# Gated delta stage of a two-layer block: four engines' instructions in another order, and clears and weight loads moved into the opening

## The chip, the core and the metric

The kernel runs on one core of a Trainium2 chip, as one launch. Its engines each run a queue of their own in order: TensorE (PE in the profile, with its weight loads as PEld), VectorE (DVE), ScalarE (ACT), GpSimd (POOL) and SyncE (SP), which here only issues DMAs. They meet at semaphores alone. The metric is the time of one execution on the device in microseconds (us), the median of the runs; lower is better.

## The reference, cut to what matters

Two layers on an input of 2 batches, 1024 tokens, 256 channels, all float32. Layer 0 is the part that counts here: layer norm and modulation, then a gated delta rule with 16 key heads and 32 value heads of size 128, then a feed-forward part; layer 1 is an attention and a routed feed-forward part.

```python
mod = silu(c) @ wmod                      # sa, ca, ga, sb, cb, gb per layer
ga = (2 * (ga >= 0) - 1) * maximum(abs(ga), 0.25)      # gb likewise
h = layernorm(x) * (1 + ca) + sa
q, k, v, z = h @ W_qkvz ; q, k, v = silu(causal_conv4(q, k, v))
q, k = l2norm(q), l2norm(k)               # two value heads to a key head
# in chunks of tokens, G = cumsum(g):
M = strict(beta * exp(G_t - G_s) * k k^T) ; A = incl(scale * exp(G_t - G_s) * q k^T)
Tinv = (I + M)^-1
u = Tinv (beta v - beta e^G k S) ; o = A u + scale e^G q S
S = e^{G_end} S + (e^{G_end - G} k)^T u
y += (rmsnorm(o * silu(z)) * norm_weight) @ W_out
x = x + ga * y
```

## The kernel before

**Stages.** An opening (0 to about 71 us: layer norm, modulation vectors, the gates' sign and size, the decay sums), the delta stage (about 73 to 2797 us), then a feed-forward stage, attention and the last feed-forward stage.

**The delta stage.** It takes 128 turns, one for each pair of a key head (16) and a chunk of 128 tokens (8). A turn carries both batches and both value heads of the key head (M = 4 tiles side by side). The order on each engine is written out by hand in one function `body(i, p, live)` per engine; in turn `i` it works on step `i`, finishes step `i - 1` and puts out step `i - 2`. The first four turns and the last four are written out, and a loop holds two turns (p = 0, then p = 1), 61 times. Below, an even turn is one with p = 0, an odd turn one with p = 1. A turn begins on TensorE with `keys_tokens` (L613).

**The inverse.** (I + M)^-1 is grown by doubling: blocks of 2 from M (`first_level`, DVE), then levels 1 to 4 in compact form, then a pair and a half level. Each level l is a chain over three engines:

- TensorE `turn_blocks(l - 1)` (L663) turns the grown blocks, DVE `blocks_t` (L1106) copies them out as `t_cmp`;
- TensorE `level_block(l)` (L671) multiplies M by the blocks, DVE `join_block(l)` (L1111) puts the result into `z_neg`;
- TensorE `grow_block(l)` (L679) multiplies both, ScalarE `grown_compact(l)` (L924, `r_cmp`) and `grown_blocks(l)` (L932, `r_blk` or `r_inv`) copy the product out for the next level.

Levels 1 to 3 of step i stand in turn i; level 4, the pair (`level_pair` L690, `join_pair` L1120, `grow_pair` L699) and the half (L708 to L722) of step i - 1 stand in the next turn.

**What lies between on TensorE**: two projections of the four tiles q, k, v0, v1 for two chunks (`project_a` and `project_b`, L593, into banks 0 and 1, copied out by ScalarE `raw_copy`, L856), the z projection in two halves (`project_z`, L645), the values' turn (`turn_v`, L654, four transposes), state products (L627, L635), `updates` (L731), `attend` (L748), `state_update` (L739), `turn_output` (L756) and `project_output` (L768).

**What lies between on the others.** DVE runs the convolution, eight tap products a turn: ops 0 and 1 are `tensor_scalar` (L1052), ops 2 to 7 `scalar_tensor_tensor` with two inputs in SBUF (L1055). It also runs `query_rows` (L1143, `qs`), `key_products` (L1077), `mix` (L1086, `m_neg`), `residues` (L1134), `weights_t` (L1094, `a_t`), `outputs` (L1162, `o`), `states` (L1152) and `add_output` (L1176, `y_res`). ScalarE runs `distances` and `decays` (L868, L873), `square_sums` (L886), `value_rows` (L896), `gated_sums` (L975, four squares with sums) and more. GpSimd runs `scales` (L1275 to L1286: `beta_r` and others, from the square sums), `gate_outputs` (L1292, `gated`), `row_differences` (L1266), `output_norms` (L1297, L1299) and `scale_outputs` (L1305, `scaled`).

**Before the first turn** SyncE loads the first head's weights, DVE clears and fills tiles (the largest clear is `y`, 4096 words a partition), and ScalarE waits for that (`dve_init`) ahead of its first copy.

Of the kernel before, what the change touches and what calls it, by code (L numbers as in the profile page):

```python
# [59 lines left out]

def opening_phase(nc, A, sh, sem):

    with ExitStack() as ctx:
# [32 lines left out]
        ld_wmod = [sem(f"op_ldwmod{k}") for k in range(2)]  # L96
        (c_e, c_s, c_r, consts, near_ps, near, rest_ps, rest, one, gps, sgn, gset) = (
# [21 lines left out]
        def _(sp):  # L119
# [20 lines left out]
            sp.wait_ge(mid_out, 16)  # L140

        @block.vector
        def _(dve):
# [30 lines left out]
            def gate_part(n):  # L174
# [6 lines left out]
                dve.tensor_copy(mag[q][:], gate_ps[n][:]).then_inc(sgn, 1)  # L181
                dve.wait_ge(sgn, 4 * n + 2)
                dve.scalar_tensor_tensor(mag[q][:], mag[q][:], -1.0, mag[q][:], ALU.mult, ALU.max).then_inc(sgn, 1)
                dve.wait_ge(sgn, 4 * n + 3)
                dve.tensor_scalar(mag[q][:], mag[q][:], 0.25, None, ALU.max).then_inc(sgn, 1)
                dve.wait_ge(sgn, 4 * n + 4)
# [22 lines left out]
            for n in range(4):  # L209
                gate_part(n)  # L210
# [35 lines left out]
            rest_mods()  # L246
            dve.wait_ge(cum, 1)
# [12 lines left out]
            dve.wait_ge(gset, 4)  # L260
# [4 lines left out]
        def _(pool):  # L265
            pool.wait_ge(consts, 5)
            for p in range(LN_PAIRS):
# [10 lines left out]
                pool.tensor_tensor(shift[q][:], shift[q][:], rstd[q][:], ALU.mult).then_inc(sft, 1)  # L278

        @block.tensor  # L280
        def _(pe):
# [59 lines left out]
            pe.wait_ge(gset, 4)  # L341
# [10 lines left out]
        def _(act):  # L352
# [29 lines left out]
            for s in range(LN_PAIRS + 3):  # L382
# [4 lines left out]
                if live(s, 3):  # L387
                    keep_ba(s - 3)
            act.wait_ge(ba_sb, LN_PAIRS)
# [12 lines left out]
def delta_phase(nc, A, sh, sem):  # L402

    with ExitStack() as ctx:
# [4 lines left out]
        w_qkv = sb("w_qkv", [P, KT, QKV])  # L409
        w_z = sb("w_z", [P, KT, RATIO * P])  # L410
        w_out = sb("w_out", [P, 2, RATIO * DIM])
        norm_w = sb("norm_w_sb", [P, 1])
# [3 lines left out]
        taps = [sb(f"taps{j}", [P, 2, 4]) for j in range(2)]  # L416
# [14 lines left out]
        z_neg = {l: sb(f"z_neg{l}", [P, M * P]) for l in COMPACT}  # L431
        r_inv = sb("r_inv", [P, M * P])
        z_pair = sb("z_pair", [P, 2, P])
# [5 lines left out]
        r_first = sb("r_first", [P, P])  # L439
        r_blk = sb("r_blk", [P, M * P])  # L440
# [146 lines left out]
        def _(pe):  # L587
# [194 lines left out]
            def body(i, p, live):  # L782
# [1857 lines left out]
```

## Time and profile before

| | us |
|---|---|
| median of 3 runs (3985.92 to 3988.38) | 3986.51 |
| profiled execution, its own time | 3991.06 |
| span of that execution | 3989.2 |
| TensorE busy | 3820.2 (96%) |
| DVE busy | 3248.4 (81%) |
| ScalarE busy | 3046.6 (76%) |
| GpSimd busy | 1036.9 (26%) |
| mean granted TensorE clock | 0.978 |

The span runs from the first to the last instruction. Busy time of an engine is the time in which one of its instructions ran. A row in order of time gives the start, the length and the instructions merged in it; brackets hold the idle time ahead of it and what ended it. Matmuls are pipelined: the length of a row reaches past the start of the next, so what a group costs TensorE is read from one start to the next.

### The profile page before, as it was taken

Reading aid. Unit: us, or ns where it says so; the run is one execution under the profiler, and the core shown is the slowest. Engines: PE = TensorE matmul, PEld = TensorE weight load, DVE = VectorE, ACT = ScalarE, POOL = GpSimd, SP = SyncE. Lnnn points to the kernel's source line nnn. Section 1 sums busy time; section 2 is a strip of 40 time slices with the busy share of each in tenths; the row PEclk is TensorE's granted clock in tenths of the full one; section 3 lists DMA queues with packets and bytes.
Section 4 is the critical chain, followed back from the end, with each engine's and each line's share of the span. In section 5 each row is a group of like instructions: output and inputs, shape, how many; then the busy total and the mean of one; then the engine's idle time right before and its main releaser. Section 6 shows DMA issues by size and latency. Waiting matters only on the chain. (4 is left out here: it accounts for less than half of the span.)

```text
span 3989.2 us, 93718 instructions
## 1 busy us (share of the span) xinstructions
PE 3820.2 (96%) x29128; PEld 2114.9 (53%) x29128; DVE 3248.4 (81%) x6996; ACT 3046.6 (76%) x9828; POOL 1036.9 (26%) x1653
## 2 busy tenths in 40 slices
PE   6999999999999999999999999998888999998999
PEld 5566666666666666566666666665712222222555
DVE  6888888888888888888888888887678999994332
ACT  3888888888888888888888888887546878787221
POOL 1233333333333333333333333332303000000221
PEclk8999999999999999999999999999979999999999
DMA  2111110111111111110111101110132122220000
GB/s 87 28 33 32 32 38 22 37 32 32 29 31 38 32 31 28 32 38 27 32 32 32 38 22 38 32 32 24 30 72 51 28 29 36 33 28 1 6 6 11
DMA packets 155745, 126.70 MB, mean 32 GB/s; under 512 B 61841, under 2 KB 131921, under 8 KB 155250
## 3 DMA queue, kind: packets, MB, share of 16 engines
q1 hardware_dynamic: 155634, 125.30, 12.9%
q8 instruction: 60, 0.98, 0.1%
q14 instruction: 51, 0.42, 0.0%
HBM read 83.39 MB, written 6.29 MB: 22 GB/s over the span
## 5 line engine op out<-in xcount | busy, mean ns | idle before, releaser
L2004 ACT ACTIVATE probs<-s_ps 128x512 f32<-128x512 f32 x1024 | 555.4, 600 | 200.0 <-PE s_ps L1936 176.2
L2071 DVE TENSOR_REDUCE row_max<-m_ps 128x1 f32<-128x1024 f32 x512 | 606.9, 1215 | 62.1 <-PE m_ps L1926 55.0
L1292 POOL TENSOR_TENSOR gated<-o,z_silu 128x512 f32<-128x512 f32 x128 | 162.3, 1268 | 1605.3 <-DVE o L1162 1591.8
L1055 DVE SCALAR_TENSOR_TENSOR conv<-raw,taps,conv 128x512 f32<-128x512 f32 x768 | 550.0, 744 | 0.0
L593 PE MATMUL bank<-h_res,w_qkv 128*128 (+1 forms) x1024 | 509.1, 620 | 11.5 <-DMA w_qkv<-in_L_attn_W_qkvz 9.1
L1111 DVE COPY_PREDICATED z_neg<-block_masks_sb,bank 128x512 f32<-128x512 int32 x512 | 373.5, 730 | 147.0 <-PE bank L671 137.1
L932 ACT ACTIVATE r_blk<-bank 32x128 f32<-32x128 f32 x1536 | 405.5, 264 | 13.4
L1936 PE MATMUL s_ps<-raw 75*128 75x512 bf16 x1024 | 316.4, 388 | 12.1 <-DMA raw<-max_part 7.9
L768 PE MATMUL bank<-w_out,o_t 128*128 (+1 forms) x1024 | 277.8, 394 | 0.8 <-ACT o_t L981 0.8
L645 PE MATMUL bank<-w_z,h_in 128*128 128x256 f32 x1024 | 278.1, 394 | 0.0
L1952 PE MATMUL pv_ps<-probs,v_unit 128*32 128x512 f32 x2048 | 275.2, 609 | 1.1 <-ACT probs L2004 0.7
L1936 PEld LDWEIGHTS s_ps<-raw 75*128 75x128 bf16 x1024 | 81.5, 97 | 343.6 <-ACT probs L2004 240.8
L593 PEld LDWEIGHTS bank<-h_res,w_qkv 128*128 128x128 f32 x1024 | 175.0, 190 | 155.2 <-issue 136.6
L679 PE MATMUL bank<-z_neg,t_cmp 128*32 128x128 f32 x4096 | 218.3, 285 | 28.5 <-DVE z_neg L1111 28.3
L1106 DVE COPY t_cmp<-bank 128x128 f32<-128x128 f32 x640 | 183.8, 287 | 65.5 <-PE bank L663 64.5
L671 PE MATMUL bank<-r_blk,m_cmp 128*32 128x128 f32 x4096 | 219.0, 285 | 14.4 <-ACT r_blk L918 11.0
L918 ACT ACTIVATE r_blk<-r_first 32x128 f32<-32x128 f32 x512 | 157.3, 307 | 63.0 <-DVE r_first L1101 58.5
L679 PEld LDWEIGHTS bank<-z_neg,t_cmp 128*32 128x32 f32 x4096 | 81.1, 108 | 230.5 <-DVE z_neg L1111 200.6
L645 PEld LDWEIGHTS bank<-w_z,h_in 128*128 128x128 f32 x1024 | 182.3, 198 | 38.8 <-issue 25.2
L862 ACT ACTIVATE conv_tanh<-conv 128x1024 f32<-128x1024 f32 x128 | 135.3, 1057 | 86.8 <-DVE conv L1055 86.8
L768 PEld LDWEIGHTS bank<-w_out,o_t 128*128 128x128 f32 x1024 | 175.3, 191 | 49.4 <-issue 25.0
L924 ACT ACTIVATE r_cmp<-bank 128x128 f32<-128x128 f32 x512 | 139.3, 272 | 76.1 <-PE bank L679 57.8
(293 smaller groups left out, 8673.8 us busy)
## 6 DMA issues: line engine op xcount, KB each, us to landing
h_in<-h_res SPq DMA_DIRECT2D x128, 256.0 KB
decay<-gate_sums SPq DMA_DIRECT2D x128, 256.0 KB, 3.4
raw<-qk_rows SPq DMA_DIRECT2D x288, 32.0 KB
w_qkv<-in_L_attn_W_qkvz SPq DMA_DIRECT2D x16, 512.0 KB
q_low<-qk_rows SPq DMA_DIRECT2D x240, 32.0 KB
w_z<-in_L_attn_W_qkvz SPq DMA_DIRECT2D x16, 256.0 KB
w_out<-in_L_attn_W_out SPq DMA_DIRECT2D x16, 256.0 KB
qk_rows<-qk_parts SPq DMA_DIRECT2D x16, 192.0 KB, 2.4
```

What stands on the lines that cost most here:

```text
L593: mm = pe.matmul(bank[ct % 2][:], w_qkv[:, k, ct * P:(ct + 1) * P], sh.h[:, k, bass.ds(c0 * (B * P), 2 * B * P)], start=(k == 0), stop=(k ...
L645: mm = pe.matmul(bank[2][:, b * 256:(b + 1) * 256], h_in[pn][:, k, b, :], w_z[:, k, :], start=(k == 0), stop=(k == KT - 1))
L671: mm = pe.matmul(bank[6][SB * m:SB * (m + 1), 0:P], m_cmp[:, SB * m:SB * (m + 1)], r_blk[:, cols(m)], start=True, stop=True)
L679: mm = pe.matmul(bank[7][SB * b:SB * (b + 1), 0:P], t_cmp[:, SB * b:SB * (b + 1)], z_neg[l][:, b * P:(b + 1) * P], start=True, stop=True)
L768: mm = pe.matmul(bank[3][:, b * 256:(b + 1) * 256], o_t[:, b * RATIO + r, :], w_out[:, bass.ds(kh % 2, 1), r * DIM:(r + 1) * DIM].rearrang ...
L932: ins = act.activation(dst[rows, :, rows], head_cols(bank[7][rows, 0:P]), ACT.Copy)
L1055: dve.scalar_tensor_tensor(conv[j][:, a], src, w, conv[j][:, a], ALU.mult, ALU.add).then_inc(dve_conv, 1)
L1111: dve.copy_predicated(z_neg[l][:].rearrange("p (b m c) -> p b m c", b=NB, m=M), sh.block_masks[:, l - 1].rearrange("p (m c) -> p m c", m=M ...
L1936: pe.matmul(ring(u, p, ("s", slot, h))[:], k_rows[p1][:, kc * P:(kc + 1) * P], q_rows[p1][:, hq, h, :], start=True, stop=True).then_inc(mm ...
L1952: mm = pe.matmul(pv_ps[32 * h:32 * h + 32, :], v_unit[buf][:, kc, :], probs[slot % 2][:, h, :], start=(kc == 0), stop=(kc == KC - 1))
L2004: act.activation(probs[slot % 2][:, h, :], ring(u, p, ("s", slot, h))[:], ACT.Exp, scale=float(HD) ** -0.5).then_inc(exp, 1)
L2071: dve.tensor_reduce(row_max[hq][:, t % 16:t % 16 + 1], m_ps[t % 2][:], AX.X, ALU.max).then_inc(red, 1)
```

## The change

It has three parts.

1. **Order in the delta stage.** On TensorE the values' turn stands ahead of `grow_block(4)`, `project_b` right behind it, then `turn_blocks(4)`, `level_pair`, `keys_state`, `grow_pair` and `project_z(0)`. On DVE `query_rows` stands ahead of `join_block(4)`, tap op 3 and `mix` ahead of `blocks_t(4)`, `residues` ahead of `copy_half`, `weights_t` behind `silu_values`. On ScalarE the `raw_copy` of bank 1 moves to the middle of the turn, that of bank 0 ahead of `grown_compact(2)`, `gated_sums` ahead of level 3's copies, `distances` behind `square_sums`, and level 4's blocks ahead of its compact copy. On GpSimd `scales` is written last in the turn, for step i instead of step i - 1 at the head of the next; taken round and round, its instructions keep the order they had.
2. **Clears and loads moved.** Tiles of the delta stage are allocated in the opening (`DeltaTiles`). Their clears (5912 words a partition in six memsets) run on GpSimd ahead of its layer-norm work, the fills on DVE in the opening, and the first head's weights are loaded from there.
3. **Gates.** DVE sets sign and size of the gates of layer 0 alone, in four instructions a part instead of five; those of layer 1 are copied raw by ScalarE and set by GpSimd in seven instructions on 1024 words a partition, in attention's unit 1.

TensorE, from level 4's first product (`level_block(4)`) to the half level's first transposes, before:

```order
L671 MATMUL bank<-r_blk,m_cmp 32x128 x4
L620 MATMUL bank<-qkv 128x256 x2
L679 MATMUL bank<-z_neg,t_cmp 32x128 x4
L645 MATMUL bank<-w_z,h_in 128x256 x2
L663 MATMUL bank<-masks_sb,r_cmp 128x128
L654 MATMUL bank<-masks_sb,qkv 128x128 x4
L690 MATMUL bank<-r_inv,m_neg 32x32 x8
L593 MATMUL bank<-h_res,w_qkv 128x512 x2
L699 MATMUL bank<-z_pair,t_cmp 32x128 x2
L627 MATMUL bank<-state,qkv 128x256 x2
L708 MATMUL bank<-masks_sb,r_inv 64x64 x4
```

The same stretch of the changed kernel (L718 is `level_block`, L701 `turn_v`, L726 `grow_block`, L640 `project`, L746 `grow_pair`, L692 `project_z`):

```order
L718 MATMUL bank<-r_blk,m_cmp 32x128 x4
L667 MATMUL bank<-qkv 128x256 x2
L701 MATMUL bank<-masks_sb,qkv 128x128 x4
L726 MATMUL bank<-z_neg,t_cmp 32x128 x4
L640 MATMUL bank<-h_res,w_qkv 128x512 x2
L710 MATMUL bank<-masks_sb,r_cmp 128x128
L737 MATMUL bank<-r_inv,m_neg 32x32 x8
L674 MATMUL bank<-state,qkv 128x256 x2
L746 MATMUL bank<-z_pair,t_cmp 32x128 x2
L692 MATMUL bank<-w_z,h_in 128x256 x2
L755 MATMUL bank<-masks_sb,r_inv 64x64 x4
```

The eleven groups are the same ones: four transposes moved ahead of level 4's second product, the projection of 512 columns moved from between the pair's two products to behind level 4, and the z projection moved behind the pair.

DVE, from the first tap product of a turn to the pair's join and what follows it, before:

```order
L1052 TENSOR_SCALAR conv<-raw,taps 128x512
L1106 COPY t_cmp<-bank 128x128
L1052 TENSOR_SCALAR conv<-raw,taps 128x512
L1111 COPY_PREDICATED z_neg<-block_masks_sb,bank 128x512
L1055 SCALAR_TENSOR_TENSOR conv<-raw,taps,conv 128x512
L1143 TENSOR_TENSOR qs<-bank,qs_scale 128x512
L1077 TENSOR_TENSOR kqk<-bank,masks_sb 128x512
L1106 COPY t_cmp<-bank 128x128
L1086 SCALAR_TENSOR_TENSOR m_neg<-decay,beta_r,kqk 128x128 x4
L1120 COPY_PREDICATED z_pair<-block_masks_sb,bank 128x128 x2
L1055 SCALAR_TENSOR_TENSOR conv<-raw,taps,conv 128x512 x2
```

The same stretch of the changed kernel (L1151 is `join_block`, L1183 `query_rows`, L1126 `mix`):

```order
L1092 TENSOR_SCALAR conv<-raw,taps 128x512
L1146 COPY t_cmp<-bank 128x128
L1092 TENSOR_SCALAR conv<-raw,taps 128x512
L1183 TENSOR_TENSOR qs<-bank,qs_scale 128x512
L1151 COPY_PREDICATED z_neg<-block_masks_sb,bank 128x512
L1095 SCALAR_TENSOR_TENSOR conv<-raw,taps,conv 128x512
L1117 TENSOR_TENSOR kqk<-bank,masks_sb 128x512
L1095 SCALAR_TENSOR_TENSOR conv<-raw,taps,conv 128x512
L1126 SCALAR_TENSOR_TENSOR m_neg<-decay,beta_r,kqk 128x128 x4
L1146 COPY t_cmp<-bank 128x128
L1160 COPY_PREDICATED z_pair<-block_masks_sb,bank 128x128 x2
L1095 SCALAR_TENSOR_TENSOR conv<-raw,taps,conv 128x512
```

The query rows moved ahead of level 4's join, and the mix and one tap product ahead of the copy of the turned blocks.

ScalarE, from `output_rows` at the end of a turn to the square sums of the next, before:

```order
L981 ACTIVATE o_t<-bank,norm_w_sb 128x512
L924 ACTIVATE r_cmp<-bank 128x128
L856 ACTIVATE raw<-bank 128x2x256
L932 ACTIVATE r_blk<-bank 32x4x32 x4
L856 ACTIVATE raw<-bank 128x2x256
L975 ACTIVATE gated_sq,o_norm<-gated 128x128 x4
L868 ACTIVATE decay<-decay 128x512
L924 ACTIVATE r_cmp<-bank 128x128
L932 ACTIVATE r_blk<-bank 32x4x32 x4
L886 ACTIVATE square,norms<-bank 128x128 x4
```

The same stretch of the changed kernel (L900 is `raw_copy`, L1019 `gated_sums`, L912 `distances`):

```order
L1025 ACTIVATE o_t<-bank,norm_w_sb 128x512
L900 ACTIVATE raw<-bank 128x2x256
L968 ACTIVATE r_cmp<-bank 128x128
L976 ACTIVATE r_blk<-bank 32x4x32 x4
L1019 ACTIVATE gated_sq,o_norm<-gated 128x128 x4
L968 ACTIVATE r_cmp<-bank 128x128
L976 ACTIVATE r_blk<-bank 32x4x32 x4
L930 ACTIVATE square,norms<-bank 128x128 x4
L912 ACTIVATE decay<-decay 128x512
```

One raw copy has left the stretch, and `distances` stands behind the square sums.

The diff, cut to the parts named (bodies of the loaders and declarations left out):

```diff
+    def clear(self, pool, sh, cleared):
+        for tile in (sh.raw[:, :, :, 0:3], self.r_blk[:], self.r_inv[:], self.z_pair[:], self.state[:], sh.y[:]):
+            pool.memset(tile, 0.0).then_inc(cleared, 1)
...
             sp.dma_start(sh.block_masks[:], A["block_masks"]).then_inc(ld_late, 16)
+            sh.delta.load(sp, A, ld_delta)
...
-            for n in range(4):
+            dve.wait_ge(ld_masks, 16)
+            sh.delta.identities(dve, sh, ones_in)
+            for n in range(2):
                 gate_part(n)
...
@@ delta stage, tensor
                 if live(1):
+                    turn_v(i - 1, q)
                     grow_block(4, i - 1)
+                if live(p - 2):
+                    project_b(i, p)
+                if live(1):
+                    turn_blocks(4, i - 1)
+                    level_pair(i - 1, q)
+                    keys_state(i - 1, q)
+                    grow_pair(i - 1)
                 if live(0):
                     project_z(i, p, 0)
...
-                    need(pe, dve_rhs, i - 1 + 1)
                     project_a(i, p)
@@ delta stage, scalar
-                    grown_compact(3, i - 1)
-                    grown_blocks(3, i - 1)
...
                     turned_half(i - 1)
+                if live(p - 2):
+                    raw_copy(pair(i, p), 2 * p + 1, pe_pb, i + 3, act_rb)
...
                 if live(1):
                     gated_sums(i - 1)
+                if live(0):
+                    grown_compact(3, i)
+                    grown_blocks(3, i)
@@ delta stage, vector
-            dve.memset(y[:], 0.0).then_inc(dve_init, 1)
...
                     silu_values(i, p)
+                    weights_t(i, p)
                 if live(1):
                     outputs(i - 1, q)
@@ delta stage, gpsimd
-                if live(1):
-                    scales(i - 1, q)
...
+                if live(0):
+                    scales(i, p)
@@ attention, gpsimd
+                if u == 1:
+                    sh.f1.gates(pool, sh)
```

## Rows read from the trace of the kernel before

**Rows 1.** Part 1 of the page: busy time and share of the span.

```profile
PE 3820.2 (96%) x29128; PEld 2114.9 (53%) x29128; DVE 3248.4 (81%) x6996; ACT 3046.6 (76%) x9828; POOL 1036.9 (26%) x1653
```

**Rows 2.** One stretch: PE, PEld, DVE, ACT, POOL busy (instructions); clock, DMA share, GB/s.

```profile
174.67:2709.03 2534.36, 2496.53 (x21905) 1545.59 (x21901) 2243.41 (x5204) 2192.45 (x7987) 835.61 (x1332) 1.00 0.11 32
```

**Rows 3.** Waits in that stretch: us in total, times, longest.

```profile
PE bank L679 <- DVE z_neg L1111: 21.5, 59, 0.4
...
DVE m_neg L1086 <- POOL beta_r L1283: 20.4, 60, 0.3
...
PE bank L671 <- ACT r_blk L918: 10.7, 60, 0.2
```

**Rows 4.** TensorE in order of time, an even and an odd turn: start, length.

```profile
1514.49 0.65 PE L613 MATMUL bank<-masks_sb,qkv 128*128 128x128 f32 x4
1514.98 0.33 PE L663 MATMUL bank<-masks_sb,r_cmp 128*128 128x128 f32 x1
...
1516.45 1.13 PE L620 MATMUL bank<-qkv 128*128 128x256 f32 x4
1517.95 0.42 PE L679 MATMUL bank<-z_neg,t_cmp 128*32 128x128 f32 x8 [0.37 <-DVE z_neg L1111]
...
1519.39 0.60 PE L654 MATMUL bank<-masks_sb,qkv 128*128 128x128 f32 x4
1519.92 0.29 PE L690 MATMUL bank<-r_inv,m_neg 32*32 32x32 f32 x16
...
1535.53 0.66 PE L613 MATMUL bank<-masks_sb,qkv 128*128 128x128 f32 x4
1536.13 0.33 PE L663 MATMUL bank<-masks_sb,r_cmp 128*128 128x128 f32 x1
...
1537.61 1.13 PE L620 MATMUL bank<-qkv 128*128 128x256 f32 x4
1538.67 0.43 PE L679 MATMUL bank<-z_neg,t_cmp 128*32 128x128 f32 x8
...
1556.43 0.33 PE L613 MATMUL bank<-masks_sb,qkv 128*128 128x128 f32 x1
```

**Rows 5.** DVE and GpSimd at the head of the same two turns.

```profile
1515.94 1.32 DVE L1052 TENSOR_SCALAR conv<-raw,taps 128x512 f32 x1
1515.94 1.04 POOL L1305 TENSOR_TENSOR scaled<-gated,o_rnorm 128x512 f32<-128x512 f32 x1
...
1517.18 0.72 DVE L1111 COPY_PREDICATED z_neg<-block_masks_sb,bank 128x512 f32<-128x512 int32 x1
...
1518.45 0.68 DVE L1143 TENSOR_TENSOR qs<-bank,qs_scale 128x512 f32<-128x512 f32 x1
...
1536.70 0.48 DVE L1052 TENSOR_SCALAR conv<-raw,taps 128x512 f32 x1
...
1538.69 0.60 POOL L1275 TENSOR_TENSOR rnorm<-norms,pw 128x4 f32<-128x4 f32 x1 [0.61 <-ACT square L886]
```

**Rows 6.** The output's chain at the end of the even turn.

```profile
1531.61 0.87 DVE L1162 SCALAR_TENSOR_TENSOR o<-bank,rnorm,qs 128x256 f32<-128x256 f32 x2
...
1532.56 1.27 POOL L1292 TENSOR_TENSOR gated<-o,z_silu 128x512 f32<-128x512 f32 x1 [13.09 <-DVE o L1162]
...
1534.13 0.30 ACT L975 ACTIVATE gated_sq<-gated 128x128 f32<-128x128 f32 x1
...
1535.47 0.20 POOL L1297 TENSOR_TENSOR o_rnorm<-o_norm,pw 128x4 f32<-128x4 f32 x1 [0.65 <-ACT gated_sq L975]
```

**Rows 7.** Opening and start of the delta stage, in order of time.

```profile
7.00 0.19 POOL L272 TENSOR_TENSOR ln_rstd<-ln_mv,pw 128x2 f32<-128x2 f32 x1 [6.54 <-DVE ln_mv L155]
...
73.11 0.08 DVE L1178 MEMSET raw<- 128x24 f32 x1 [1.95 <-PEq L2551]
...
77.50 8.72 PE L593 MATMUL bank<-h_res,w_qkv 128*128 128x512 f32 x16 [9.10 <-DMA w_qkv<-in_L_attn_W_qkvz]
```

**Rows 8.** Groups of GpSimd instructions: the clear of 4096 words a partition.

```profile
L1598 POOL MEMSET v_aug<- 128x4096 f32 x1 | 3.5, 3511 | 0.0
```

More of the change, by code:

```diff
@@ L265, in _ @@
         def _(pool):
+            sh.delta.clear(pool, sh, cleared)
             pool.wait_ge(consts, 5)
@@ L388, in _ @@
                     keep_ba(s - 3)
+            for n in (2, 3):
+                act.wait_ge(gps, n + 1)
+                act.activation(sh.gate[:].rearrange("p l g b d -> p (l g b d)")[:, n * 512:(n + 1) * 512], gate_ps[n][:], ACT.Copy).then_inc(raw_out, 1)
             act.wait_ge(ba_sb, LN_PAIRS)
@@ L408, in delta_phase @@
         raw = sh.raw
[L409 to L412, printed above, removed]
+        dt = sh.delta
+        w_qkv, w_z, w_out, norm_w, taps = dt.w_qkv, dt.w_z, dt.w_out, dt.norm_w, dt.taps
+        z_neg, r_inv, z_pair, r_first, r_blk, state = dt.z_neg, dt.r_inv, dt.z_pair, dt.r_first, dt.r_blk, dt.state
         h_in = [sb(f"h_in{p}", [P, KT, B, P]) for p in range(2)]
@@ L448, in delta_phase @@
         qs = sb("qs", [P, M, P])
-        state = sb("state", [P, B, RATIO, P])
         o = sb("o", [P, M, P])
@@ L1176, in add_output @@
                 dve.tensor_tensor(yt, bank[3][:], yt, ALU.add).then_inc(dve_y, 1)
-            dve.memset(raw[:, :, :, 0:3], 0.0)
-            dve.memset(state[:], 0.0)
-            dve.memset(r_blk[:], 0.0)
-            dve.memset(r_inv[:], 0.0)
-            dve.memset(z_pair[:], 0.0)
-            for l in COMPACT:
-                dve.tensor_copy(z_neg[l][:].rearrange("p (m n) -> p m n", m=M), ident.unsqueeze(1).to_broadcast([P, M, P]))
-            for b in range(NB):
-                rows = slice(SB * b, SB * (b + 1))
-                dve.tensor_copy(head_cols(r_first[rows]), ident[rows, rows].unsqueeze(1).to_broadcast([SB, M, SB]))
-            dve.wait_ge(ld_const, 16)
-            dve.tensor_scalar(norm_w[:], norm_w[:], float(P) ** 0.5, None, ALU.mult)
-            dve.memset(y[:], 0.0).then_inc(dve_init, 1)
-            dve.wait_ge(dve_init, 1)
             dve.sem_inc(dve_y, 1)
@@ L1233, in body @@
                     blocks_t(0, i)
[L1234 to L1236 removed]
+                conv_ops(5, 6, 7)
                 if live(0):
@@ L2107, in load, with gates @@
             sp.dma_start(self.expand_f[j * E8:(j + 1) * E8, :], A["f1_expand"]).then_inc(self.loaded, 16)
+    def gates(self, pool, sh):
+        raw = sh.gate[:, 1].rearrange("p g b d -> p (g b d)")
+        pool.tensor_scalar(self.sign[:], raw, 0.0, None, ALU.is_ge).then_inc(self.gated, 1)
+        pool.tensor_scalar(self.size[:], raw, 0.25, None, ALU.max).then_inc(self.gated, 1)
+        pool.wait_ge(self.gated, 2)
+        pool.tensor_tensor(self.size[:], self.size[:], self.sign[:], ALU.mult).then_inc(self.gated, 1)
+        pool.wait_ge(self.gated, 3)
+        pool.tensor_scalar(self.sign[:], raw, 0.0, None, ALU.is_lt).then_inc(self.gated, 1)
+        pool.wait_ge(self.gated, 4)
+        pool.tensor_scalar(raw, raw, -0.25, None, ALU.min).then_inc(self.gated, 1)
+        pool.wait_ge(self.gated, 5)
+        pool.tensor_tensor(raw, raw, self.sign[:], ALU.mult).then_inc(self.gated, 1)
+        pool.wait_ge(self.gated, 6)
+        pool.tensor_tensor(raw, raw, self.size[:], ALU.add).then_inc(self.gated, 1)
+        pool.wait_ge(self.gated, 7)
     def fold(self, pool, sh):
```

122 lines of the change are left out of this document (66 added, 56 removed).

## The prediction

> **What bounds the kernel now.** I read the page's busy shares first: TensorE is busy for 96% of the span, the next engine for 81% [rows 1]. Then one stretch of steady turns, from the start of turn 4 to that of turn 125: 2534.36 us for 121 turns, so 20.945 us a turn, TensorE busy for 98.5% of it and at its full clock, 1.00, the 2.4 GHz level [rows 2]. So a turn is TensorE's own work plus what little it waits, and no reordering can give more than those waits. Third, who waits for whom in that stretch: TensorE waited for level 4's join 59 times of about 0.36, once in each even turn, and for the first blocks' copy 60 times of 0.18, once in each odd turn [rows 3]. Fourth, two neighbouring turns in order of time, piece by piece, since a row's modelled end hides part of a wait [rows 4]. The even turn takes 21.04 us (1514.49 to 1535.53), the odd one 20.90 (to 1556.43). From L620 to level 4's second product it takes 1.50 in the even turn and 1.06 in the odd one: 0.44 of wait. From L613 to the turn of level 3's blocks it takes 0.49 and 0.60: 0.11 of wait for ScalarE's compact copy. With the 0.18 of the odd turn, that is 0.73 us in two turns, 0.365 a turn, that waiting visibly costs.
>
> Why the even turn waits is in DVE's rows [rows 5]: the second tap product takes 1.32 us where the odd turn's takes 0.48, and it starts in the same moment, 1515.94, as GpSimd's scaling of the outputs, which reads and writes SBUF for 1.04. The join behind it starts 0.76 later than it would, and level 4 with it.
>
> **Part 1, the order.** I walk one turn, t = 0 at the start of L613, with the starts of the odd turn [rows 4] and its durations. The eleven groups moved on TensorE are the same, so their own time does not change; only waits can go or come.
>
> *Level 4's join.* The values' turn takes 0.53 (1519.39 to 1519.92) and now covers it: TensorE comes to level 4's second product at 1538.67 - 1535.53 = 3.14, less the 0.11 of wait at its head, plus 0.53, less about 0.1 because L620 is followed by full-width work: 3.47. DVE must have joined by then. Its second tap product ends at 1.65 in the odd turn (1536.70 + 0.48). The query rows follow (0.68, ready once the state product is done, about 1.7), then the join (0.72), each overlapping the next by 0.08: done at 3.1 [rows 5]. That is 0.35 early. In the even turn both start 0.2 to 0.3 later (DVE goes round the loop there) and it is about 0.2 early. So the 0.44 goes, if the second tap product is not blocked again.
>
> *Is it?* GpSimd's order is the same round and round, so "norms last" moves nothing by itself; the norm's time is set by its inputs. Before, the outputs `o` start at 1531.61, gating runs 1532.56 to 1533.83, the four squares start at 1534.13 and the norm at 1535.47, 0.06 ahead of the next turn [rows 6]. Now `a_t` stands ahead of `o` on DVE: 0.60 later. Gating then ends at 1534.43, the squares start right behind it, because one raw copy has left ScalarE's queue there, and the norm starts 1.34 after them, at 1535.83: 0.30 to 0.37 into the next turn instead of 0.06 before it. The power op (about 1.0) and the hand-over put the scaling at t = 1.65 to 1.9 instead of 1.31 (1536.84). The second tap product starts at 1.17 in odd turns and 1.45 in even ones. It is ahead of the scaling in both, so it runs its 0.48.
>
> *Level 3's compact copy.* `distances` is gone from in front of it, but the squares are there now: they end at about 1534.49 + 1.17 = 1535.66. TensorE's product for it starts 0.36 before the turn and is done at 1535.60. A wash; the 0.11 of the odd turn shrinks to 0 to 0.05.
>
> *The projection, moved.* It needs nothing new. Behind it the turn of level 4's blocks comes about 1.8 later and finds its copy done, although the blocks now go first (1.09 ahead of it): t = 5.3 against 5.65. The pair's second product has lost the projection as cover and keeps the state product, 1.06 us. The mix (1.14) now stands ahead of the copy and the pair's join. With the mix starting at 4.9 to 5.25 the join ends at 6.7 to 7.0, and TensorE comes at 7.13: just covered. If the mix starts at 5.6 it is 0.27 late. The mix waits for GpSimd's `beta_r`, whose work starts behind the scaling: 60 times before it waited 0.34 for it [rows 3]. I leave 0.1 a turn for this.
>
> *First blocks.* `residues` ahead of the copies puts level 1's turned blocks at 9.7 and the first blocks' copy at 9.6, against TensorE at 10.04: the 0.18 goes. The raw copy of bank 1 now stands ahead of the z gate and the half level's copies on ScalarE; those have over 1 us to spare, since a projection of 1.9 us follows on TensorE. Level 1's join, behind three tap products in a row, ends 0.3 ahead of its product.
>
> Small waits that I show no rows for (ScalarE's `u` and `o_t`, and the starting gap of the moved projection) stay or pay for that 0.1. So I take 0.365 off a turn: 20.58. Over the 121 turns that is 44 us; the first and last turns, in which half the work is missing, I count at nothing. The ends of this term: nothing at all if every wait comes back, and 0.50 a turn, 61 us, if the small ones go as well.
>
> **Part 2, the opening.** The stage starts at 73.11 and the first projection at 77.50, on its weights [rows 7]. With the weights there already, and ScalarE no longer held by the clear of `y`, it starts with the stage: 4.4 us. GpSimd's clears: 4096 words take 3.51 [rows 8], so 5912 take 5.1, with six issues about 5.5, done at about 6.3. GpSimd's first layer-norm op was at 7.00 [rows 7], so the cover is 0.7; DVE's small ops on the condition may stand behind a memset, which costs 0 to 1. DVE has fewer gate ops (two parts instead of four), which were not what it waited for in the end. Take 4 us saved; ends 0 and 5.
>
> **Part 3, the gates in attention.** Seven GpSimd ops of 1024 words: four with one input at up to 0.9 each, three with two inputs at twice the 1.27 of 512 words: 11 us, in a stage where GpSimd is nearly empty. Cost 0, up to 3 if a value unit behind it comes late.
>
> **Sum.** The profiled execution took 3991.06, 4.6 above the median. 3991.06 - 44 - 4 = 3943; against the median, 3986.5 - 48 = 3938.
>
> **The shared port.** The odd turn's rows show GpSimd's add taking 0.60 where it takes 0.20 elsewhere, while DVE ran a tap product with two SBUF inputs [rows 5]. The Trainium skill (SBUF — State Buffer, "Who interferes with whom") says that a DVE instruction with two SBUF inputs and a GpSimd instruction that reads SBUF exclude each other for the whole instruction, whoever starts first. The trace agrees, and it speaks against this change: a later scaling ends where tap op 2 begins.
>
> **Rivals.**
>
> *A. GpSimd's scales get stuck behind tap products.* With the scaling ending at 2.8 to 3.0 and tap op 2 starting at 3.0, the add may be held until 3.7 (as its 0.60 shows once), the chain of 1.85 to `beta_r` ends at 5.6, and the mix, pair join and first blocks follow 0.3 late. For: the margin is 0.1. Against: it needs DVE to win the race each time. The turn is then 20.82: 15 us saved, and 4: 3967.
>
> *B. The blocked tap product stays, in both turns.* If the scaling starts before tap op 1, that product takes 1.32 again and the join, now behind the query rows, is ready at 3.9 (even) and 3.65 (odd) instead of 3.47; with the mix late too I get 21.08 and 20.88, a mean of 20.98. For: it happened in 60 turns. Against: the norm comes 0.4 later now. No change: -4 from the opening, +4 from the turns, 3987.
>
> *C. Slower: the outputs' chain holds level 3.* The squares stand ahead of level 3's compact copy, and the chain to them (join, silu, `a_t`, outputs, gating, four squares) has no slack, as worked out above. If it slips by d, level 3's copy, the blocks' turn and level 4 slip by d in every turn. It costs from d = 0.37 on. With d = 0.6 (another instruction's length, say gating held at the port) the turn is 21.18: 28 us more, less 4: 4010. Against: ScalarE's own queue is lighter there.
>
> *D. The change does less than it says.* GpSimd's order does not change; a part that gives nothing, priced in already.
>
> **Chances.** Forecast 0.55 (own range 3912 to 3958), A 0.18, B 0.13, C 0.09, and 0.05 for something else, spread over no change and slower. What a measurement can tell here is about 0.2%, 8 us. Faster: 0.55 + 0.18 and a little = 0.74; within 0.2%: 0.14; slower: 0.12. The range goes from all small waits gone (3986.5 - 61 - 5 = 3920, with some room: 3912) to B with a little room, 3990; it leaves out C and the ends, under 2 in 10.
>
> **What would show it.** A mean turn of 20.5 to 20.65 with no idle time of TensorE for `z_neg` at level 4; the second tap product at 0.48 in both turns; the norm's add 0.3 after L613; the first projection at about 73. Wrong if the mix waits for `beta_r` by more than 0.3 in most turns (A), if tap products of 1.3 remain (B), or if TensorE waits for `r_cmp` at L613's successor (C).

## The result, and the profile after

The changed kernel takes 3963.3 us (median of six runs, 3961.3 to 3967.1), the kernel before 3986.2 (six runs, 3984.9 to 3989.0): a ratio of 0.9941, 95% interval 0.9929 to 0.9954, or 23 us saved. I had forecast 48 saved (3938) with a range of 3912 to 3990. The sign is right, but half of the expected gain is missing; rival A had 3967.

The profiled execution took 3961.3 us (span 3959.5), 29.7 less than the profiled one of before. Part 1 of its page, against [rows 1]: TensorE does the same work in less time.

```profile
PE 3821.2 (97%) x29128; PEld 2114.2 (53%) x29128; DVE 3190.3 (81%) x6978; ACT 3032.5 (77%) x9830; POOL 1104.1 (28%) x1666
```

The stretch from the start of turn 4 to that of turn 125, against [rows 2] (columns as there):

```profile
168.88:2680.18 2511.30, 2499.22 (x21906) 1545.41 (x21902) 2195.37 (x5204) 2177.42 (x7987) 878.54 (x1331) 1.00 0.11 32
```

That is 20.755 us a turn instead of 20.945, where I had forecast 20.58. Read by parity, it is 20.633 for the even turns (20.995 before) and 20.878 for the odd ones (20.894 before): the even turn gave its 0.36, the odd turn nothing. GpSimd is busy for 43 us more with the same 11 instructions a turn, DVE for 48 less. That is the first hint: GpSimd now stands waiting inside its instructions where DVE stood before.

Waits of the same stretch, against [rows 3] (total, times, longest):

```profile
PEld bank L710 <- ACT r_cmp L968: 62.9, 182, 0.4
...
PEld bank L746 <- DVE z_pair L1160: 55.3, 121, 0.5
...
DVE m_neg L1126 <- POOL beta_r L1306: 47.5, 120, 0.5
...
PE bank L726 <- DVE z_neg L1151: 0.6, 1, 0.6
```

TensorE's wait for level 4's join is gone (59 times before, once now). The mix's wait for `beta_r` has doubled: 120 times of 0.40 instead of 60 of 0.34.

TensorE in one odd turn, in order of time, against [rows 4] (L613 is now L660, L663 is L710, L654 is L701, L679 is L726):

```profile
1519.04 0.66 PE L660 MATMUL bank<-masks_sb,qkv 128*128 128x128 f32 x4
1519.62 0.33 PE L710 MATMUL bank<-masks_sb,r_cmp 128*128 128x128 f32 x1
...
1522.07 0.60 PE L701 MATMUL bank<-masks_sb,qkv 128*128 128x128 f32 x4
1522.60 0.43 PE L726 MATMUL bank<-z_neg,t_cmp 128*32 128x128 f32 x8
...
1525.20 1.13 PE L674 MATMUL bank<-state,qkv 128*128 128x256 f32 x4
1526.36 0.41 PE L746 MATMUL bank<-z_pair,t_cmp 128*32 128x128 f32 x4
...
1539.86 0.32 PE L660 MATMUL bank<-masks_sb,qkv 128*128 128x128 f32 x1
```

Two pieces are too long. From L660 to L710 it still takes 0.58 (0.60 before, 0.49 where nothing waits). From L674 to the pair's second product it takes 1.16, and 1.20 in the even turn before (1.26 in some others), where the product's own time is 1.06. This wait is new. What DVE did in that turn:

```profile
1520.22 0.47 DVE L1092 TENSOR_SCALAR conv<-raw,taps 128x512 f32 x1
...
1521.56 0.73 DVE L1151 COPY_PREDICATED z_neg<-block_masks_sb,bank 128x512 f32<-128x512 int32 x1
1522.18 0.74 DVE L1095 SCALAR_TENSOR_TENSOR conv<-raw,taps,conv 128x512 f32<-128x512 f32 x1
...
1523.43 0.75 DVE L1095 SCALAR_TENSOR_TENSOR conv<-raw,taps,conv 128x512 f32<-128x512 f32 x1
1524.56 1.14 DVE L1126 SCALAR_TENSOR_TENSOR m_neg<-decay,beta_r,kqk 128x128 f32<-128x128 f32 x4 [0.37 <-POOL beta_r L1306]
...
1525.81 0.49 DVE L1160 COPY_PREDICATED z_pair<-block_masks_sb,bank 128x128 f32<-128x128 int32 x2
```

And GpSimd beside it:

```profile
1519.34 0.20 POOL L1320 TENSOR_TENSOR o_rnorm<-o_norm,pw 128x4 f32<-128x4 f32 x1 [0.48 <-ACT gated_sq L1019]
...
1520.81 1.04 POOL L1328 TENSOR_TENSOR scaled<-gated,o_rnorm 128x512 f32<-128x512 f32 x1
1522.06 0.20 POOL L1298 TENSOR_TENSOR rnorm<-norms,pw 128x4 f32<-128x4 f32 x1 [0.22 <-POOL scaled L1328]
1522.34 1.45 POOL L1300 TENSOR_TENSOR rnorm<-rnorm,pw 128x4 f32<-128x4 f32 x1
1523.87 0.38 POOL L1304 TENSOR_TENSOR beta_r<-gate_in,rnorm 128x4 f32<-128x4 f32 x1
1524.32 0.20 POOL L1306 TENSOR_TENSOR beta_r<-beta_r,rnorm 128x4 f32<-128x4 f32 x1
```

In this odd turn the norm comes at t = 0.30, the scaling ends at t = 2.81, and the second tap product keeps its 0.47, all as forecast. The even turn before it, which starts at 1498.41, was a near thing. There the norm came at t = 0.12, and the scaling started 0.05 behind the second tap product (DVE, then GpSimd):

```profile
1499.84 0.48 DVE L1092 TENSOR_SCALAR conv<-raw,taps 128x512 f32 x1
```

```profile
1499.89 1.32 POOL L1328 TENSOR_TENSOR scaled<-gated,o_rnorm 128x512 f32<-128x512 f32 x1
```

Here GpSimd paid (1.32 instead of 1.04). The distance is 0.04 to 0.07 in 59 of the 61 even turns; in one they start together, the tap product takes 1.32 again, and that turn takes 21.14.

In both turns the chain to `beta_r` starts at about t = 3.02, behind the scaling, and two of its instructions of four words are stretched beside DVE's tap products of two SBUF inputs: the power op from 1.01 (its time in kernels below) to 1.45, the next from 0.20 to 0.38. Over the 121 turns the power op took 1.33 to 1.45 in the 95 in which a tap product had started first, and 1.01 in the 26 in which none had; in 25 of those the first add had been held instead, for 0.72. So `beta_r` is there at t = 5.5 and the mix starts 0.37 late.

### The profile page after: what moved, and what is told of

It reads as the page before. It is cut to its first block and busy times, and to the rows that moved or that the text cites. A ratio compares the mean times of both kernels' runs of the same rounds, so it can differ in the third digit from the quotient of the medians.

```text
span 3959.5 us, 93778 instructions
## 1 busy us (share of the span) xinstructions
PE 3821.2 (97%) x29128; PEld 2114.2 (53%) x29128; DVE 3190.3 (81%) x6978; ACT 3032.5 (77%) x9830; POOL 1104.1 (28%) x1666
## 5 line engine op out<-in xcount | busy, mean ns | idle before, releaser
L640 PE MATMUL bank<-h_res,w_qkv 128*128 (+1 forms) x1024 | 510.7, 622 | 5.3 <-SPq L606 5.0
L1151 DVE COPY_PREDICATED z_neg<-block_masks_sb,bank 128x512 f32<-128x512 int32 x512 | 375.0, 732 | 102.6 <-PE bank L718 88.2
L815 PE MATMUL bank<-w_out,o_t 128*128 (+1 forms) x1024 | 289.3, 405 | 0.8 <-ACT o_t L1025 0.8
L692 PE MATMUL bank<-w_z,h_in 128*128 128x256 f32 x1024 | 277.8, 394 | 0.0
L1019 ACT ACTIVATE gated_sq<-gated 128x128 f32<-128x128 f32 x512 | 151.8, 297 | 151.3 <-POOL gated L1315 151.3
L640 PEld LDWEIGHTS bank<-h_res,w_qkv 128*128 128x128 f32 x1024 | 175.0, 190 | 165.7 <-issue 152.0
L726 PE MATMUL bank<-z_neg,t_cmp 128*32 128x128 f32 x4096 | 218.3, 285 | 6.8 <-DVE z_neg L1151 6.8
L718 PE MATMUL bank<-r_blk,m_cmp 128*32 128x128 f32 x4096 | 218.7, 285 | 2.3 <-ACT r_blk L976 1.5
L815 PEld LDWEIGHTS bank<-w_out,o_t 128*128 128x128 f32 x1024 | 174.7, 190 | 57.4 <-issue 34.7
L692 PEld LDWEIGHTS bank<-w_z,h_in 128*128 128x128 f32 x1024 | 182.3, 198 | 39.9 <-issue 26.4
L1126 DVE SCALAR_TENSOR_TENSOR m_neg<-decay,beta_r,kqk 128x128 f32<-128x128 f32 x512 | 146.7, 349 | 51.2 <-POOL beta_r L1306 51.2
```

What stands on the lines that cost most here:

```text
L640: mm = pe.matmul(bank[ct % 2][:], w_qkv[:, k, ct * P:(ct + 1) * P], sh.h[:, k, bass.ds(c0 * (B * P), 2 * B * P)], start=(k == 0), stop=(k ...
L692: mm = pe.matmul(bank[2][:, b * 256:(b + 1) * 256], h_in[pn][:, k, b, :], w_z[:, k, :], start=(k == 0), stop=(k == KT - 1))
L718: mm = pe.matmul(bank[6][SB * m:SB * (m + 1), 0:P], m_cmp[:, SB * m:SB * (m + 1)], r_blk[:, cols(m)], start=True, stop=True)
L726: mm = pe.matmul(bank[7][SB * b:SB * (b + 1), 0:P], t_cmp[:, SB * b:SB * (b + 1)], z_neg[l][:, b * P:(b + 1) * P], start=True, stop=True)
L815: mm = pe.matmul(bank[3][:, b * 256:(b + 1) * 256], o_t[:, b * RATIO + r, :], w_out[:, bass.ds(kh % 2, 1), r * DIM:(r + 1) * DIM].rearrang ...
L1151: dve.copy_predicated(z_neg[l][:].rearrange("p (b m c) -> p b m c", b=NB, m=M), sh.block_masks[:, l - 1].rearrange("p (m c) -> p m c", m=M ...
```

## The experiments

Time is the median of each; the turn is the mean over turns 4 to 124 of its profile, odd and even apart.

| kernel | us | ratio to before (95%) | odd | even | mean |
|---|---|---|---|---|---|
| before | 3986.2 | | 20.894 | 20.995 | 20.945 |
| changed | 3963.3 | 0.9941 (0.9929 to 0.9954) | 20.878 | 20.633 | 20.755 |
| before_again | 3986.5 | 1.0000 (0.9990 to 1.0010) | 20.897 | 21.002 | 20.950 |
| open_only | 3985.0 | 0.9996 (0.9982 to 1.0010) | 20.896 | 20.995 | 20.946 |
| order_only | 3964.8 | 0.9943 (0.9929 to 0.9956) | 20.928 | 20.631 | 20.778 |
| values_back | 4040.4 | 1.0131 (1.0115 to 1.0146) | 21.394 | 21.346 | 21.370 |
| scales_first | 3984.5 | 0.9994 (0.9980 to 1.0008) | 21.246 | 20.641 | 20.941 |
| weights_back | 3979.3 | 0.9981 (0.9966 to 0.9995) | 20.938 | 20.859 | 20.898 |
| both | 3967.8 | 0.9952 (0.9938 to 0.9966) | 21.080 | 20.515 | 20.795 |
| late_scale | 3939.4 | 0.9882 (0.9867 to 0.9897) | 20.609 | 20.509 | 20.559 |
| late_keep_at | 3949.6 | 0.9908 (0.9892 to 0.9925) | 20.797 | 20.501 | 20.648 |
| late_clear | 3935.0 | 0.9871 (0.9854 to 0.9887) | 20.611 | 20.504 | 20.557 |

### The two halves: open_only and order_only

open_only is the changed kernel with the four loops' bodies of before, order_only the kernel before with the four new bodies. before_again is the kernel before, profiled a second time.

> The changed opening with the delta stage's four loops in their old order. Both theories: the first projection starts about 5.5 us earlier, as in the changed kernel, so about 3981 (5 to 6 below before), and the order is then worth 17 to 18. If the two parts don't add up (the earlier start lost again later in the stage), under 2 us.

> The new order of the four loops with the old opening. If the parts add up: before less 21 to 22, 3965, since the opening alone measured 1.6 less. If the opening is worth the 4 us that its profile shows and the medians hide it: before less 18 to 19, 3968.

> The kernel before, unchanged, for a second profile of it: both theories 3986. The first profile was 4.6 above the median of its kernel; if that lies in the opening, the first projection starts before 77.5 here; if behind the delta stage, what follows the last turn is shorter than 1237.5.

The parts multiply to 0.9939, and 0.9941 was measured for the whole: they add up. The opening gave 1.6 us, the order 22 to 23, so the first expectation of open_only was wrong by a factor of three. The second profile of before says why. Its first projection, then the same in open_only and in the changed kernel (TensorE, in order of time, what it waited for in brackets):

```profile
74.68 3.72 PE L593 MATMUL bank<-h_res,w_qkv 128*128 128x512 f32 x4 [8.97 <-DMA w_qkv<-in_L_attn_W_qkvz]
```

```profile
73.39 4.80 PE L640 MATMUL bank<-h_res,w_qkv 128*128 128x512 f32 x6 [4.98 <-SPq L606]
```

```profile
71.86 6.68 PE L640 MATMUL bank<-h_res,w_qkv 128*128 128x512 f32 x11 [4.98 <-SPq L606]
```

Before took 74.68 here, not the 77.50 of [rows 7]. The two profiles of before differ by 5.9 in their span (3989.2 and 3983.3), and not in the opening alone: 2.8 lie ahead of the first projection and 4.0 behind the start of the last turn (1237.5 and 1233.5), while the turns themselves took 0.9 more in the second. Both halves of what I expected of before_again are there. The changed opening spreads too, from 71.50 to 73.47 over the eight profiles that have it as it stands.

Where the spread comes from can be read in TensorE's rows. The same eight products of the opening, in before and then in before_again:

```profile
25.21 3.73 PE L319 MATMUL gate_ps<-wmod,c_rep 128*128 128x256 f32 x8
```

```profile
24.45 1.95 PE L319 MATMUL gate_ps<-wmod,c_rep 128*128 128x256 f32 x8
```

In before TensorE's products take about twice as long until 29.5; in before_again only until 23.6. The second profile is 2.9 ahead by then and still 2.8 at the first projection. The view of the granted clock reads 1.00 for both stretches (24 to 29.5), so it doesn't tell which level TensorE had; the factor is that between its two levels. In the eight profiles of the changed opening the pace rises between 27.1 and 29.7 (27.6 in the changed kernel, 29.6 in open_only), and the later it does, the later the first projection starts. The wait ahead of the projection shrank by 4.0 (8.97 to 4.98), but the changed opening reaches it 1.2 (changed) to 2.7 us (open_only) later than before_again. Two profiles with the same late pace are before and open_only: their last products of the opening start at 67.79 and 67.81, and the first projection at 77.50 and 73.39. That is 4.1 us, as forecast. Why the pace rises early in one execution and late in another was not settled; of the three profiles with the old opening two had it early (74.68, and 74.67 in order_only), of the nine with the clears moved (late_clear below is the ninth) none.

### The values' turn undone: values_back

```diff
                 if live(1):
-                    turn_v(i - 1, q)
                     grow_block(4, i - 1)
                 if live(p - 2):
                     project_b(i, p)
                 if live(1):
                     turn_blocks(4, i - 1)
+                    turn_v(i - 1, q)
```

> The changed kernel with the values' turn back behind the turn of level 4's blocks, all else kept. Theory: TensorE reaches level 4's second product 0.53 earlier, at t = 3.03 of the turn, while the join behind the query rows ends at 3.3 to 3.5: a wait of 0.3 to 0.5 in each turn, 20.75 + 0.35 = 21.1, 4005. Rival (the values' turn covers nothing, the join is early anyway): 3963.

Slower by 77 us against the changed kernel, twice the expectation. The expected wait for the join is there, 0.27 in odd and 0.32 in even turns in the mean (from L667 to L726 it takes 1.24 and 1.29 instead of 0.97). A second one doubles it. Waits of its turns 4 to 124:

```profile
ACT v_beta L940 <- PE bank L701: 116.8, 121, 1.5
...
DVE n_cmp L1139 <- ACT m_cmp L954: 81.5, 121, 0.9
```

ScalarE's value rows wait for the turned values, and ScalarE works in order: the compact mix stands behind them, and behind that the copy of the grown pair (L984, `r_inv`), for which TensorE waits at L755: from L692 to L755 it takes 1.46 in odd and 1.59 in even turns instead of 1.06. So the move of `turn_v` is worth more than the cover of 0.53 for which I priced it: it also lets ScalarE's queue through. It is the part of the change without which the rest loses.

### GpSimd's order: scales_first

```diff
                 if live(2):
                     gate_outputs(i - 2, p)
                 if live(0):
                     row_differences(i, p)
+                if live(0):
+                    scales(i, p)
                 if live(2):
                     output_norms(i - 2)
                     scale_outputs(i - 2)
-                if live(0):
-                    scales(i, p)
```

> The changed kernel with GpSimd's scales for the coming turn (norm, add, power op, scaling, beta_r) ahead of its norms and scaling of the outputs. Theory (the mix waits for beta_r, and the pair's second product with it): beta_r is ready over 1 us before the mix, DVE's wait of 0.5 for it goes (120 in the steady stretch), TensorE's wait for z_pair goes, turns 20.50 even and 20.68 odd, 0.16 a turn less, so about 3944. Rival (the mix's wait lies beside other work, and the odd turn's length comes from the order of TensorE's own groups): 3963, no change. Other side: the outputs' scaling comes 1 us later, and the transposition of the outputs or the second tap product waits for it; then 3963 to 3990.

The expected wait goes: `beta_r` is early, the stretch from L674 to the pair's second product takes 1.06 in both turns, and z_pair's wait falls from 55.3 to 40.1, the 0.33 of each turn that only hands over (late_scale below has the same 40.1). And yet the kernel is as slow as before. The scaling of the outputs, 5.2 us later now, meets the tap product behind the mix. DVE and GpSimd in an odd turn:

```profile
1454.96 1.62 DVE L1095 SCALAR_TENSOR_TENSOR conv<-raw,taps,conv 128x512 f32<-128x512 f32 x1
```

```profile
1455.00 1.04 POOL L1328 TENSOR_TENSOR scaled<-gated,o_rnorm 128x512 f32<-128x512 f32 x1
```

The product takes 1.62 instead of 0.74, the first blocks and everything behind them on DVE come late, and TensorE loses 0.20 from L755 to L710 and 0.30 in the z gate's second half. In the odd turn level 3's compact copy is a little later too: from L660 to L710 it takes 0.64, in the changed kernel 0.59. Most odd turns take 21.27, and some even ones 20.97 beside 20.49. My theory was right on the wait and wrong on its worth: removing it moved the collision.

### The place of a_t: weights_back

```diff
                 if live(0):
                     join_block(1, i)
                     gates_silu(i, p)
+                    weights_t(i, p)
                 if live(-1):
                     silu_keys(i + 1, q)
                 if live(0):
                     blocks_t(1, i)
                     join_block(2, i)
                     silu_values(i, p)
-                    weights_t(i, p)
```

> The changed kernel with DVE's a_t back ahead of silu_keys, so that outputs, gating, squares and norm come 0.6 earlier. By the prediction's rival B the outputs' scaling then starts with the second tap product (1.3 instead of 0.48), the join of level 4 is late behind the query rows, and the mix too: turns 20.9 to 21.1, 3990 to 4010. Theory that level 3's compact copy is late behind the four squares: the wait for r_cmp in odd turns shrinks, 0.1 in every second turn, 6 us, 3957, if the tap product isn't blocked.

Slower than the changed kernel by 16 us, less than the 27 to 47 expected. Rival B's first half is there, the blocked tap product with its 1.32 in every odd turn (1.06 in even turns, their median). DVE, GpSimd and TensorE in an odd turn that starts at 1445.33:

```profile
1446.47 1.32 DVE L1092 TENSOR_SCALAR conv<-raw,taps 128x512 f32 x1
...
1448.32 0.72 DVE L1151 COPY_PREDICATED z_neg<-block_masks_sb,bank 128x512 f32<-128x512 int32 x1
```

```profile
1446.47 1.04 POOL L1328 TENSOR_TENSOR scaled<-gated,o_rnorm 128x512 f32<-128x512 f32 x1
```

```profile
1449.09 0.43 PE L726 MATMUL bank<-z_neg,t_cmp 128*32 128x128 f32 x8 [0.24 <-DVE z_neg L1151]
```

The outputs' chain is 0.6 earlier, its scaling starts with the second tap product, and TensorE stands idle for level 4's join for 0.24; from L701 to L726 it takes 0.84 instead of 0.53 (0.88 in even turns). The second half of rival B is not there: with the scaling over at t = 2.18, `beta_r` is early, and although the mix starts no earlier than in the changed kernel (t = 5.52), TensorE is itself 0.3 late and finds the pair joined (1.06). The wait for r_cmp went, as the other theory had it.

### Both edits, and the scaling held back: both, late_scale, late_keep_at

> Both edits: scales ahead of the outputs' norms on GpSimd, and a_t ahead of silu_keys on DVE. Theory: no wait of the mix for beta_r, none of level 3's blocks for r_cmp in odd turns, and the outputs' norm is after the scales anyway, so no tap product is blocked by an early scaling: 20.5 in both turns, 3935 to 3940. Rival (blocked products matter more than waits for beta_r): as weights_back or 3963.

It came out at 3967.8, 30 above the expectation, with turns of 21.08 and 20.51. The two parities show a race decided both ways. DVE and then GpSimd, first the odd turn at 1438.47, then the even one at 1459.55:

```profile
1445.22 1.61 DVE L1095 SCALAR_TENSOR_TENSOR conv<-raw,taps,conv 128x512 f32<-128x512 f32 x1
...
1466.27 0.74 DVE L1095 SCALAR_TENSOR_TENSOR conv<-raw,taps,conv 128x512 f32<-128x512 f32 x1
```

```profile
1445.24 1.04 POOL L1328 TENSOR_TENSOR scaled<-gated,o_rnorm 128x512 f32<-128x512 f32 x1
...
1466.34 1.58 POOL L1328 TENSOR_TENSOR scaled<-gated,o_rnorm 128x512 f32<-128x512 f32 x1
```

Where the records put GpSimd's start 0.02 behind DVE's, DVE lost 0.87; where 0.07 behind, GpSimd lost 0.54 and TensorE lost nothing. This is no chance. In the nine profiles other than the late ones, the two start within 0.2 of each other 902 times in turns 4 to 124. DVE lost all 378 in which GpSimd's start is recorded earlier or at most 0.042 behind, GpSimd all 524 in which it is recorded 0.043 or more behind. So each parity has its winner because its distance repeats from turn to turn. An even turn of 20.49 is one in which nothing waits. What remained was to move the scaling away from every tap product. late_scale is `both` with one wait more, by which the scaling stays until DVE has put in the first blocks:

```diff
                 pool.wait_ge(pl_on, 2 * n + 2)
                 need(pool, pe_xt, n)
+                need(pool, dve_r0, n + 3, STEPS)
                 pool.tensor_tensor(scaled[:], gated[:], ...
```

> Scales first, a_t ahead of silu_keys, and GpSimd's scaling of the outputs waits until DVE has put in the first blocks (r_first), so that it runs beside rhs and the half level's copies, which read one input from PSUM, and never beside a tap product. Theory (every loss seen so far is a tap product or another two-input instruction of DVE excluding a GpSimd instruction): the tap products stay at 0.74, the odd turn loses its 0.48, turns 20.50 even and 20.60 odd, 0.20 a turn under the changed kernel, about 3938. Rival: the scaling 3.4 us later makes the turn of the outputs or o_t late, 3950 to 3970.

3939.4, as expected to 2 us, and 24 below the changed kernel. GpSimd, then DVE, in an odd turn:

```profile
1427.65 1.01 POOL L1322 TENSOR_TENSOR o_rnorm<-o_rnorm,pw 128x4 f32<-128x4 f32 x1
1430.42 1.04 POOL L1329 TENSOR_TENSOR scaled<-gated,o_rnorm 128x512 f32<-128x512 f32 x1 [1.76 <-DVE r_first L1141]
```

```profile
1428.70 0.74 DVE L1095 SCALAR_TENSOR_TENSOR conv<-raw,taps,conv 128x512 f32<-128x512 f32 x1
...
1430.16 1.12 DVE L1174 SCALAR_TENSOR_TENSOR rhs<-bank,ks_scale,v_beta 128x128 f32<-128x128 f32 x4
1431.19 0.28 DVE L1166 COPY z_half<-bank 128x128 f32<-128x128 f32 x1
```

An instruction that waits 1.76 us more made the kernel faster. The groups of its tap products and of the scaling in turns 4 to 124 (busy, mean ns of one) show none held, where in `both` the first has a mean of 818 and the last of 1293 (GpSimd's `qs_scale`, off the path, is still held, for 0.71 instead of 0.20, and costs nothing):

```profile
L1095 DVE SCALAR_TENSOR_TENSOR conv<-raw,taps,conv 128x512 f32<-128x512 f32 x726 | 519.9, 744 | 0.0
...
L1329 POOL TENSOR_TENSOR scaled<-gated,o_rnorm 128x512 f32<-128x512 f32 x121 | 125.9, 1040 | 211.6 <-DVE r_first L1141 211.6
```

late_keep_at leaves a_t where the changed kernel has it:

> Scales first and the scaling of the outputs held until r_first, but a_t kept where the changed kernel has it. It prices a_t's place alone against late_scale (3939). Theory (the squares then stand in front of level 3's compact copy): the wait for r_cmp comes back at the head of each turn that follows an odd one, 0.10 to 0.20, and sets off no other: 20.50 and 20.75, 3946 to 3950. Rival (a_t's place doesn't matter once no tap product is blocked): 3939.

3949.6: a_t's place costs 10 us (0.089 a turn times 121 is 10.8), nearly all in the odd turn, where L660 to L710 takes 0.64 instead of 0.49. This is level 3's compact copy behind the four squares. Against the changed kernel, which has a_t in the same place, late_keep_at is 13.7 us faster: so much do the early `beta_r` and the held scaling give by themselves.

### The opening's clear: late_clear

```diff
-        for tile in (..., self.z_pair[:], self.state[:], sh.y[:]):
+        for tile in (..., self.z_pair[:], self.state[:]):
...
+            pool.memset(sh.y[:], 0.0).then_inc(cleared, 1)
             pool.wait_ge(cleared, 6)
```

> late_scale with the clear of y behind the layer norm's GpSimd work instead of ahead of it. Theory (the clear excluded a small DVE product of 8 elements for 2.7 us at the start): that product takes under 0.2, the first layer-norm instruction on GpSimd is back at 7.0 from 7.7, the first projection 0.7 earlier, 3938.7. Rival (the first layer-norm instruction waits for the load, not for the small product): 7.7 stays. The total can't tell 0.7 us; the profile can.

In the changed kernel, GpSimd and DVE at the start:

```profile
2.44 3.52 POOL L92 MEMSET y_res<- 128x4096 f32 x1
7.69 0.19 POOL L324 TENSOR_TENSOR ln_rstd<-ln_mv,pw 128x2 f32<-128x2 f32 x1 [1.73 <-DVE ln_mv L202]
```

```profile
3.29 2.69 DVE L240 TENSOR_SCALAR c_exp<-c_exp 128x8 f32<-128x8 f32 x1 [2.30 <-ACT c_exp L408]
```

The same two in late_clear:

```profile
3.11 0.17 DVE L240 TENSOR_SCALAR c_exp<-c_exp 128x8 f32<-128x8 f32 x1 [2.11 <-ACT c_exp L409]
```

```profile
6.97 0.20 POOL L324 TENSOR_TENSOR ln_rstd<-ln_mv,pw 128x2 f32<-128x2 f32 x1 [4.46 <-DVE ln_mv L202]
```

Right: 0.72 us, inside the 0 to 1 that the prediction allowed for small ops behind a clear. The median, 3935.0 (3932.4 to 3940.6), is the lowest of all; its distance to late_scale is more than this edit explains, and the two profiles lie 1.0 apart. Against the kernel before it saves 51 us.

## Why the prediction was wrong

- **The bound.** Right. TensorE's waits were all there was to gain; a turn without any takes 20.50 to 20.60, and late_scale reaches it.
- **Level 4's join.** Right. The values' turn covers it, TensorE arrives at t = 3.56 (forecast 3.47), the join starts at 2.52, and the 0.44 is gone. It came back in one even turn of 61, the one with the blocked tap product. values_back shows that the values' turn is the cover, and that it also frees ScalarE's queue, which I had not seen.
- **The second tap product.** Right in odd turns, and for the reason given: norm at t = 0.30, scaling at 1.77, well behind the product at 1.18. In even turns it was luck: I had the scaling at 1.65 to 1.9 against a product at 1.45, and it came at 1.48 against 1.43, just on the side of the tie on which GpSimd pays. weights_back moves the norm back and has the 1.32 again.
- **Mix and pair.** This is the step that failed first. I had the mix at 4.9 to 5.25 and left 0.1 a turn, to be paid by other small gains that did not come, so that the wait stood in the sum at nothing. The mix starts at 5.4 to 5.5, because the chain of 1.85 to `beta_r` takes 2.5: two of its instructions meet tap products. I had weighed the shared port for the scaling and for the first add only, not for the power op and the products behind. The pair's second product, robbed of the projection as cover, is late by 0.11 in even and 0.14 in odd turns in the mean: 15 us of the 121 turns. late_keep_at, where it is on time, is 13.7 us faster.
- **Level 3's compact copy.** Called "a wash", shrinking to 0 to 0.05; in odd turns it stayed at 0.09 plus 0.04 behind it. late_keep_at against late_scale prices it at 10 us where nothing else waits. In the changed kernel I can only show the pieces: 0.13 in each of 60 turns, 8 us.
- **Sum of the turns.** Forecast 20.58, measured 20.755; the two steps above make 0.19, and late_scale without them is at 20.559. So the missing 21 us of the turns (44 forecast, 23 measured) have their place.
- **The first blocks' 0.18.** Right, from L692 to L718 it takes 0.96 in both turns. Before it took 1.21 in the odd one, so the wait was worth 0.25, not 0.18. The odd turn is no shorter all the same, because it lost 0.14 at the pair and 0.11 in the two groups ahead of level 3's block product (L710 and the first half of L815).
- **The opening.** Sized at 4, measured 1.6 by the medians of open_only (interval of its ratio: from 7 saved to 4 lost). The mechanism was right: the wait went, and at equal pace of TensorE it is worth 4.1. What the forecast left out is that this pace differs from execution to execution by up to 2.8 us. I had noted that my profile lay 4.6 above the median and subtracted this in the sum, without asking in which stage it lay.
- **The gates in attention.** Right in the cost of 0, wrong in the sizes. The seven instructions take 18.5 us on GpSimd instead of 11: those of 1024 words with one input take 2.78 each (forecast up to 0.9), those with two 2.34. From the first product into `s_ps` to the last into `pv_ps` attention takes 739.1 in the changed kernel, 739.2 in before_again and 741.3 in before.
- **The rivals.** A named the loss, scales late behind DVE's tap products, with a turn of 20.82 and 3967: nearest to what happened, though it had the first add held in every turn, and that happened in 25 of the 60 odd turns only (those of 20.93 rather than 20.83). B is real one edit away. C did not come as a chain, only its first 0.1 in odd turns. D was right in its premise: GpSimd's cyclic order is the old one.

What stays open is why TensorE's pace rises early in the opening of some executions and late in others, what the opening gives in the median (from 7 saved to 4 lost), and why the tie between the two engines falls at a recorded distance of 0.04 us and not at 0.

## What to carry to other kernels

Where two engines share a port, an edit is not priced by the one collision that it removes: list every instruction of the one that can collide, in time, against every one of the other, for the new times, small ones too. When an instruction must not meet another, give it a wait that puts it beside instructions that it cannot meet; if its result is wanted later still, as here 4.6 us after its end, the wait is free. Keep a margin too: a start 0.05 us on the right side of a tie, as in the even turns here, is luck. And take the size of a stage's term from two profiles, when the one at hand does not agree with the median, and compare them where TensorE runs at the same pace.

## What the runs showed of the hardware

- Instructions of four words on GpSimd are held by DVE too: the power op took 1.45 instead of 1.01 where a tap product was already running, the following product 0.38 instead of 0.20. The other way round it did no harm. In `both` the power op was first, by 0.11:

```profile
1441.39 1.01 POOL L1300 TENSOR_TENSOR rnorm<-rnorm,pw 128x4 f32<-128x4 f32 x1
```

```profile
1441.50 0.74 DVE L1095 SCALAR_TENSOR_TENSOR conv<-raw,taps,conv 128x512 f32<-128x512 f32 x1
```

  Both took their normal time, although they ran side by side for 0.74, and so they did in all 121 turns of that stretch. A tap product of one input that started inside the power op was not held either (0.49, in the even turns of the changed kernel). The Trainium skill (SBUF — State Buffer, "Who interferes with whom") calls the shared port pair an exclusive lock and says, of DVE's two-port modes, that whoever issues first gets it for the whole instruction. For the scaling of 512 words the traces agree (0.87 and 0.54 lost); for the power op of four words they do not.
- Between the scaling and a tap product the order of the starts decides who pays, with the tie at a recorded distance of 0.04: GpSimd had its normal time up to 0.042 behind DVE (378 times), DVE from 0.043 on (524 times).
- A clear on GpSimd, which reads nothing, held a DVE product of 8 words for 2.69 us until the clear was over; moved away, the product took 0.17.
- DVE instructions that take one input from PSUM (rhs, z_half) ran beside GpSimd's scaling at 1.12 and 0.28, the scaling at 1.04: neither was held.
